# Attention scores from normalised rows and folded weights: one projection fewer in a two-layer graph kernel

## The chip, the cores and the metric

The kernel runs on one core of a Trainium2 chip. The metric is device time in microseconds of one execution. TensorE (PE, its weight loads PEld) multiplies, VectorE is DVE, ScalarE is ACT, GpSimd is POOL, SyncE (SP) issues the DMAs.

## The reference

`x` is 2048 x 256, `adj` 2048 x 2048. Cut to what matters here:

```python
h = maximum(layernorm(x), 0)
q = h @ Wq.T + bq;  k = h @ Wk.T + bk;  v = h @ Wv.T + bv
a = q @ k.T / 16 + adj + adj
x = x + softmax(a) @ v
h = maximum(layernorm(x), 0)
x = x + graph_attention_with_two_mlps(h, adj, ...)     # stages C to F of the kernel
```

## The kernel before

Everything is written out by hand for each engine, with semaphores between them; the order of each engine's instructions is the order of the source. `T` is 16 tiles of 128 rows, `NCH` four blocks of `CH` = 512 rows, `TPC` four tiles in a block, `KC` = 2 halves of the 256 features. Fp32 products that have to be exact are made of three fp32r products: each operand is kept as a head (rounded by ACT when it copies it) and a rest (DVE: value minus head), and `PRODUCTS` multiplies head by head, head by rest and rest by head.

**The prologue** (up to 51 us). For each block `g` DVE takes the row statistics (`row_stats`, lines 1020 to 1025), POOL raises variance + eps to the power -0.5 (line 428), DVE normalises the four tiles (`normalise_rows`, line 1030), and PE transposes them into PSUM banks 4 and 5 (`transpose_h`, line 707). ACT writes the relu as head (`relu_head`, line 506), DVE the rest (`relu_rest`, line 1036), into `hT`. Then come the projections of the block, `NP` = 8 units of six matmuls: two halves of q and two of k (line 726, 512 columns), and v for four tiles (line 729, 256 columns). `PROJ` sets their order, and six PSUM banks (`PROJ_BANKS`) are used in turn: unit `m` waits until unit `m - 6` has been taken out of its bank by ACT (`proj_head`, lines 513 and 516) and by DVE (`proj_rest`, lines 1046 and 1051). PE transposes block `g + 1` after the q and k units of block `g`, so before its v units. All five weight and bias loads count on one semaphore, `weights_in`, for which ACT waits before it rounds the three weight matrices (line 499).

POOL adds `bv` to the rows of `x_sb` (`bv_added`, line 434) and after that copies the q columns of tiles 0 and 1 into `qcur` (`copy_q`, line 439). PE forms a small product of the second layer, `wTbd` by `vbd` (line 737), when all projections are through.

**Stage B** (51 to 275 us), a loop over the 16 tiles: PE makes the scores of tile `k` (line 747, `qcur` by `khl`, 24 matmuls of 512 columns), DVE adds twice the adjacency and takes the maximum (lines 1088, 1093, 1095), ACT the exponential (line 528). PE transposes the probabilities of tile `k - 1` (line 756), ACT and DVE split them, and PE multiplies them with `vhl` (`attend`, line 774): for each row tile a matmul of 512 columns (v's head and rest side by side) and one of 256. Division, residual, the second layer norm and its projection (line 790, fp32, which the trace shows as two passes for one instruction) follow, a tile later.

The later stages (graph attention, two MLPs, batch norms) are not touched by the change.

## Time and profile before

| | |
|---|---|
| median of 3 runs (lowest, highest) | 772.82 us (771.46, 773.14) |
| the profiled execution | 774.9 us |
| its span, first to last instruction | 773.1 us |
| PE busy | 714.3 us (92%) |
| DVE busy | 583.0 us (75%) |
| ACT busy | 442.6 us (57%) |
| POOL busy | 168.6 us (22%) |

The span is what the trace covers; the execution's own time lies 1.8 us above it. The busy time of a group is the union of its instructions; since matmuls overlap, the mean duration of one (mean ns) is longer than the spacing between two. In the chain of waits a group's time is that spacing times the count, because each instruction counts there only until the next one takes over.

### The profile page before, as it was taken

How to read it: one execution, taken by the hardware profiler on the slowest of the kernel's cores; microseconds unless marked ns; L12 is line 12 of the kernel's file. 1: busy time of each engine (PE TensorE's matmuls, PEld its weight loads, DVE VectorE, ACT ScalarE, POOL GpSimd, SP SyncE). 2: the span in 40 equal slices, each digit the busy share in tenths (PEclk: the TensorE clock that was granted, in tenths of full speed). 3: DMA queues.
4: the chain of work that ended last, by engine and by line, in shares of the span. 5: the costliest groups of instructions: out<-in, count | busy, mean ns of one | idle time of the engine just before them, and what ended most of it. 6: DMA issues, size and time to landing. Idle time of an engine off the chain costs nothing.

```text
span 773.1 us, 18840 instructions
## 1 busy us (share of the span) xinstructions
PE 714.3 (92%) x7174; PEld 623.7 (81%) x7174; DVE 583.0 (75%) x994; ACT 442.6 (57%) x565; POOL 168.6 (22%) x181
## 2 busy tenths in 40 slices
PE   7999999999999858998899989998899899999995
PEld 6888888888888747877777777777786799999994
DVE  6959887887888668999999999999986534343336
ACT  3534433334343379999999999999964411111112
POOL 1510000000100025444444444444420000000000
PEclk9999999999999987999999999999999999999999
DMA  8005354443634504777677766776639599999913
GB/s 272 1 1 214 114 181 145 154 172 111 214 109 163 171 20 190 299 313 290 273 294 294 281 271 278 292 296 273 271 116 407 226 425 426 425 426 428 429 68 109
DMA packets 30645, 182.47 MB, mean 236 GB/s; under 512 B 3600, under 2 KB 9104, under 8 KB 9104
## 3 DMA queue, kind: packets, MB, share of 16 engines
q1 hardware_dynamic: 30608, 181.95, 59.7%
q8 instruction: 26, 0.43, 0.2%
q14 instruction: 11, 0.09, 0.0%
HBM read 100.15 MB, written 81.79 MB: 235 GB/s over the span
## 4 chain that ended last, share of the span: by engine, by line
PE 41%; issue 32%; DVE 14%; POOL 8%; DVEq 2%; ACT 1%; DMA 1%; SPq 0%; POOLq 0%
PE banks L774 11%; PE banks L747 9%; POOL eb L466 8%; DVE att L1193 7%; PE banks L862 7%; PE banks L756 4%; PE bank L747 3%; DVE eb L1185 2%; PE banks L726 2%; PE banks L929 1%; PE banks L875 1%; PE banks L729 1%; PE banks L790 1%; DMA bvb<-in_bv 1%; DVE hmax L1185 1%
## 5 line engine op out<-in xcount | busy, mean ns | idle before, releaser
L1185 DVE CUSTOM_DVE_ANT_0 eb<-eb,adjt 128x2048 f32<-128x2048 f32 x64 | 146.7, 2292 | 20.2 <-POOL eb L466 19.6
L466 POOL TENSOR_SCALAR eb<-eb 128x2048 f32<-128x2048 f32 x64 | 121.9, 1904 | 162.3 <-DVE hmax L1185 156.1
L592 ACT ACTIVATE eb<-eb,hneg 128x2048 f32<-128x2048 f32 x64 | 128.4, 2006 | 7.2 <-POOL hneg L470 3.2
L588 ACT ACTIVATE eb<-f2b,fnat 128x2048 f32<-128x2048 f32 x64 | 127.3, 1992 | 0.3 <-PE banks L862 0.2
L862 PE MATMUL banks<-ident,eb 128*128 128x128 f32 x768 | 100.4, 282 | 27.7 <-DVE att L1193 26.0
L875 PE MATMUL banks<-att,xw 128*64 128x128 f32 x2048 | 125.7, 276 | 0.0
L862 PEld LDWEIGHTS banks<-ident,eb 128*128 128x128 f32 x768 | 85.1, 143 | 42.5 <-DVE att L1193 42.5
L875 PEld LDWEIGHTS banks<-att,xw 128*64 128x64 f32 x2048 | 110.5, 137 | 10.6 <-issue 10.6
L1193 DVE COPY att<-banks 128x1536 f32<-128x1536 f32 x64 | 112.2, 1754 | 2.9 <-PE banks L862 2.9
L774 PE MATMUL banks<-vhl,att_hl 128*128 128x512 f32 (+1 forms) x512 | 102.8, 348 | 0.0
L535 ACT ACTIVATE att_hl<-banks 128x512 fp32r<-128x512 f32 x64 | 38.4, 600 | 103.3 <-PE banks L756 102.0
L774 PEld LDWEIGHTS banks<-vhl,att_hl 128*128 128x128 f32 x512 | 81.0, 191 | 11.2 <-DVE att_hl L1103 0.2
L747 PE MATMUL banks<-khl,qcur 128*128 128x512 f32 x288 | 72.4, 396 | 0.0
L1103 DVE TENSOR_TENSOR att_hl<-banks,att_hl 128x512 fp32r<-128x512 f32 x64 | 44.2, 691 | 25.1 <-ACT att_hl L535 24.6
L747 PEld LDWEIGHTS banks<-khl,qcur 128*128 128x128 f32 x288 | 53.0, 188 | 10.8
L957 PE MATMUL banks<-ring,emb 128*64 128x128 f32 x960 | 55.7, 274 | 0.0
L957 PE MATMUL bank<-ring,emb 128*64 128x128 f32 x960 | 55.7, 274 | 0.0
L957 PEld LDWEIGHTS banks<-ring,emb 128*64 128x64 f32 x960 | 52.1, 137 | 1.8
L957 PEld LDWEIGHTS bank<-ring,emb 128*64 128x64 f32 x960 | 52.1, 137 | 1.7
L862 PE MATMUL bank<-ident,eb 128*128 128x128 f32 x256 | 43.0, 292 | 9.2 <-ACT eb L592 9.2
L666 ACT ACTIVATE scratch<-banks,vec 128x128 f32<-128x128 f32 x32 | 10.0, 365 | 69.1 <-PE banks L973 69.1
L862 PEld LDWEIGHTS bank<-ident,eb 128*128 128x128 f32 x256 | 27.5, 143 | 20.6 <-issue 19.3
(145 smaller groups left out, 920.0 us busy)
## 6 DMA issues: line engine op xcount, KB each, us to landing
att_dram<-att SPq DMA_DIRECT2D x60, 1024.0 KB, 4.3
ring<-att_dram SPq DMA_DIRECT2D x30, 2048.0 KB, 17.6
adjt<-in_adj SPq DMA_DIRECT2D x16, 1024.0 KB, 6.7
adjm_dram<-msk SPq DMA_DIRECT2D x16, 1024.0 KB, 4.8
adjt<-adjm_dram SPq DMA_DIRECT2D x16, 1024.0 KB, 6.4
x_sb<-in_x SPq DMA_DIRECT2D x4, 512.0 KB, 6.9
out<-ob SPq DMA_DIRECT2D x8, 256.0 KB, 2.4
wqkv<-in_wqT SPq DMA_DIRECT2D x1, 256.0 KB, 3.6
```

The costliest lines, as they stand in the source:

```text
L466: pool.tensor_scalar(eb[:, h], eb[:, h], ABOVE_ONE, 0.5, ALU.add, ALU.mult).then_inc(sig_ready, 1)
L535: act.activation(att_hl[:, 0, g * CH:(g + 1) * CH], bank[4 + g % 2][:], ACT.Copy).then_inc(probsT_head, 1)
L588: act.activation(eb[:, h], f2b[:, h], ACT.Tanh, bias=f1).then_inc(tanh_ready, 1)
L592: act.activation(eb[:, h], eb[:, h], ACT.Exp, bias=hneg[:, b, h:h + 1], accum_out=hsum[:, b, h:h + 1]).then_inc(exp_ready, 1)
L747: last = pe.matmul(bank[n][:], qcur[:, b, a + c], khl[:, z + c, n * CH:(n + 1) * CH], start=(c == 0 and a == z), stop=(c == KC - 1 and a > 0))
L774: last = pe.matmul(pv[:, 0:width], att_hl[:, part, j * P:(j + 1) * P], vhl[:, j, 0:width], start=(g == 0 and n == 0), stop=(g == NCH - 1 a ...
L862: last = pe.transpose(bank[n][:, t * P:(t + 1) * P], eb[:, h, j * P:(j + 1) * P], ident[:])
L875: last = pe.matmul(bank[4 + KC * b + c][m * E:(m + 1) * E, 0:P], xw[:, j, h * E:(h + 1) * E], att[:, h, j * P:(j + 1) * P], start=(j == 0) ...
L957: last = pe.matmul(bank[c][m * E:(m + 1) * E, 0:P], emb[:, j, h * E:(h + 1) * E], src[:, m, j * P:(j + 1) * P], start=(j == 0), stop=(j == ...
L1103: dve.tensor_tensor(att_hl[:, 1, cs], bank[4 + g % 2][:], att_hl[:, 0, cs].bitcast(F32), ALU.subtract).then_inc(probsT_rest, 1)
L1185: dve.tensor_tensor_reduce(eb[:, h], eb[:, h], adjt[:, b], 1.0, -3.0e38, ALU.mult, ALU.max, hmax[:, b, h:h + 1]).then_inc(hmax_ready, 1)
L1193: dve.tensor_copy(att[:, h, CH:4 * CH].rearrange("p (b n) -> p b n", b=3), banks123[:]).then_inc(attB, 1)
```

## The change

The scores are rewritten: q k^T with q = Wq h + bq and k = Wk h + bk becomes h'(Wq^T Wk)h and terms in the biases. So the keys are the rows of relu(layernorm(x)) themselves, and only one projection, by the folded matrix, is made.

- Weights: PE transposes Wq and Wk (8 transposes), ACT copies them out, PE multiplies Wq^T Wk in fp32 (4 matmuls of 256 columns, `fold_weights`), ACT and DVE split the result into `wqk_hl`. `fold_key_bias` (4 matmuls of one column) and `fold_biases` (6 of one column) make the bias terms.
- `relu_head` and `relu_rest` write straight into `khl`; `hT` is gone. The two k units of each block are gone, `NP` is 6, and a block's units run v first, then q. PE transposes the next block after the v units.
- The term of the key bias is two further columns of the v weights (258 columns instead of 256); its sum for each row, `row_shift`, enters the maximum (`row_max`: one more DVE instruction for each tile). `vhl` has rows of 2 x 258 values, of which `attend` reads 2 x 256.
- DVE still normalises block 0; ACT normalises blocks 1 to 3 (`normalise_head`, 4 instructions for a block, with a bias that DVE makes, `normalise_bias`).
- POOL copies the q columns of tiles 0 and 1 after the first block's units, ahead of the `bv` sums. SP issues the loads in another order (`bv` and the first adjacency rows last), each with a semaphore of its own.
- The product of line 737 moves to the start of block 2. Several buffers move down by 256 bytes.

```diff
-        vhl = at("vhl", [P, T, 2 * D], 96, F32R)
...
+        vhl = at("vhl", [P, T, 2, D + 2], 95.75, F32R)
...
-        PROJ = [(which, f) for which in range(2) for f in range(KC)] + [(2, t) for t in range(TPC)]
+        PROJ = [(2, t) for t in range(TPC)] + [(0, f) for f in range(KC)]
...
-                    for n, w in enumerate((wqT, wkT, wvT)):
-                        sp.dma_start(wqkv[:, n], w.rearrange("(c p) d -> p c d", p=P)).then_inc(weights_in, 16)
-                    sp.dma_start(vec[:], cols).then_inc(weights_in, 16)
-                    sp.dma_start(bvb[:], bv.partition_broadcast(P)).then_inc(weights_in, 16)
-            for k in range(2):
-                sp.dma_start(adjt[:, k], adj[k * P:(k + 1) * P, :]).then_inc(adj_in[k], 16)
-
+                    for n, (w, landed) in enumerate(((wqT, wq_in), (wkT, wk_in))):
+                        sp.dma_start(wqkv[:, n], w.rearrange("(c p) d -> p c d", p=P)).then_inc(landed, 16)
+                    sp.dma_start(vec[:], cols).then_inc(vec_in, 16)
+                    sp.dma_start(wqkv[:, 2], wvT.rearrange("(c p) d -> p c d", p=P)).then_inc(wv_in, 16)
...
+            sp.dma_start(bvb[:], bv.partition_broadcast(P)).then_inc(bv_in, 16)
+            for k in range(2):
+                sp.dma_start(adjt[:, k], adj[k * P:(k + 1) * P, :]).then_inc(adj_in[k], 16)
...
-            pool.wait_ge(weights_in, 16 * N_WEIGHT_DMAS)
+            def copy_q(k, b):
+                pool.tensor_copy(qcur[:, b], qhl[:, :, tile_cols(k)]).then_inc(qcur_ready, 1)
+
+            pool.wait_ge(proj_split, NP)
+            copy_q(0, 0)
+            copy_q(1, 1)
+            pool.wait_ge(bv_in, 16)
...
-
-
-            def copy_q(k, b):
-                pool.tensor_copy(qcur[:, b], qhl[:, :, tile_cols(k)]).then_inc(qcur_ready, 1)
-
-            pool.wait_ge(proj_split, NP * NCH - TPC)
-            copy_q(0, 0)
-            copy_q(1, 1)
...
-            act.wait_ge(weights_in, 16 * N_WEIGHT_DMAS)
-            act.activation(bq_s[:], vec[:, BQ], ACT.Copy, scale=1.0 / 32).then_inc(bq_ready, 1)
-            for which in range(3):
-                act.activation(whl[:, which, 0:KC], wqkv[:, which], ACT.Copy,
-                               scale=1.0 / 32 if which == 0 else 1.0).then_inc(w_headed, 1)
+            def normalise_head(g):
+                act.wait_ge(nbias_ready, g)
+                for t in range(TPC * g, TPC * (g + 1)):
+                    act.activation(hn_all[:, t], x_sb[:, t], ACT.Identity, bias=nbias1[:, t:t + 1],
+                                   scale=rstd1[:, t:t + 1]).then_inc(hn_rest_ready, 1)
...
+            act.wait_ge(wqk_done, 1)
+            act.activation(wqk_hl[:, 0:KC], bank[7].rearrange("p (c d) -> p c d", c=KC), ACT.Copy, scale=1.0 / 32
+                           ).then_inc(wqk_headed, 1)
+            act.wait_ge(shift_done, 1)
+            act.activation(qbias[:], bank[3][:, 0:KC], ACT.Copy, scale=1.0 / 32).then_inc(qbias_ready, 1)
+            act.activation(qk_const[:], bank[3][:, KC:KC + 1], ACT.Copy, scale=1.0 / 16).then_inc(qk_const_ready, 1)
+            normalise_head(1)
+            act.wait_ge(qbias_ready, 1)
             for m in range(NP * NCH):
                 proj_head(m)
-                if m % NP == 2 * KC - 1 and m // NP + 1 < NCH:
+                if m % NP == TPC - 1 and m // NP + 1 < NCH:
                     relu_head(m // NP + 1)
+                if m % NP == NP - 1 and m // NP + 2 < NCH:
+                    normalise_head(m // NP + 2)
...
+            def fold_key_bias():
+                pe.wait_ge(nat_ready, 1)
+                pe.wait_ge(vec_in, 16)
+                for c in range(KC):
+                    for a in range(KC):
+                        last = pe.matmul(bank[6][:, c:c + 1], wq_nat[:, a, c * P:(c + 1) * P], vec[:, BK, a:a + 1],
+                                         start=(a == 0), stop=(a == KC - 1))
+                last.then_inc(wc_done, 1)
...
+            def fold_weights():
+                pe.wait_ge(nat_ready, 2)
+                for c in range(KC):
+                    for a in range(KC):
+                        last = pe.matmul(bank[7][:, c * D:(c + 1) * D], wq_nat[:, a, c * P:(c + 1) * P], wk_nat[:, a],
+                                         start=(a == 0), stop=(a == KC - 1))
+                last.then_inc(wqk_done, 1)
...
+            def fold_biases():
+                for e in range(KC):
+                    for a in range(KC):
+                        pe.matmul(bank[3][:, e:e + 1], wk_nat[:, a, e * P:(e + 1) * P], vec[:, BQ, a:a + 1],
+                                  start=(a == 0), stop=(a == KC - 1))
+                for a in range(KC):
+                    last = pe.matmul(bank[3][:, KC:KC + 1], vec[:, BK, a:a + 1].broadcast_to([P, P]),
+                                     vec[:, BQ, a:a + 1], start=(a == 0), stop=(a == KC - 1))
...
             pe.wait_ge(const_ready, 3)
-            keep_warm(18, bank[7])
+            keep_warm(14, bank[7])
+            transpose_weight(0, wq_in)
+            transpose_weight(1, wk_in)
+            fold_key_bias()
+            keep_warm(8, bank[2])
             transpose_h(0)
-            keep_warm(8, bank[7])
-            pe.wait_ge(w_split, 3)
+            fold_weights()
+            fold_biases()
+            keep_warm(6, bank[2])
+            pe.wait_ge(w_split, 1)
+            pe.wait_ge(wc_split, 1)
...
                 if m % NP == 0:
                     pe.wait_ge(hT_split, KC * (g + 1))
+                if m == 3:
+                    pe.wait_ge(qbias_ready, 1)
+                    pe.wait_ge(qk_const_ready, 1)
+                if m == TPC:
+                    pe.wait_ge(wqk_split, 1)
+                if m == 2 * NP:
+                    pe.wait_ge(heads_in, 16 * 3 * H)
+                    for c in range(KC):
+                        last = pe.matmul(bank[4][:, 4 * c:4 * c + 4], wTbd[:, c], vbd[:, c])
+                    last.then_inc(wv_done, 1)
                 wait(pe, proj_split, m - 5)
                 for n, (a, z) in enumerate(PRODUCTS):
                     for c in range(KC):
                         if which < 2:
-                            w, h = whl[:, which, KC * a + c, f * P:(f + 1) * P], hT[:, g % 2, KC * z + c]
+                            w, h = wqk_hl[:, KC * a + c, f * P:(f + 1) * P], khl[:, KC * z + c, g * CH:(g + 1) * CH]
                             last = pe.matmul(dst, w, h, start=(n == c == 0), stop=(n == 2 and c == KC - 1))
                         else:
-                            h, w = hT[:, g % 2, KC * a + c, f * P:(f + 1) * P], whl[:, 2, KC * z + c]
-                            last = pe.matmul(dst[:, 0:D], h, w, start=(n == c == 0), stop=(n == 2 and c == KC - 1))
+                            j = TPC * g + f
+                            h, w = khl[:, KC * a + c, j * P:(j + 1) * P], wv_hl[:, KC * z + c]
+                            last = pe.matmul(dst[:, 0:D + 2], h, w, start=(n == c == 0), stop=(n == 2 and c == KC - 1))
                 last.then_inc(proj_done, 1)
-                if m % NP == 2 * KC - 1 and g + 1 < NCH:
+                if m % NP == TPC - 1 and g + 1 < NCH:
                     transpose_h(g + 1)
 
-            pe.wait_ge(heads_in, 16 * 3 * H)
             pe.wait_ge(proj_split, NP * NCH)
-            for c in range(KC):
-                last = pe.matmul(bank[7][:, 4 * c:4 * c + 4], wTbd[:, c], vbd[:, c])
-            last.then_inc(wv_done, 1)
...
-                    last = pe.matmul(pv[:, 0:width], att_hl[:, part, j * P:(j + 1) * P], vhl[:, j, 0:width],
+                    last = pe.matmul(pv[:, 0:width], att_hl[:, part, j * P:(j + 1) * P], vhl[:, j, 0:2 - part, 0:D],
...
-                    dve.scalar_tensor_tensor(hT[:, g % 2, KC + c], bank[4 + c][:], 0.0,
-                                             hT[:, g % 2, c].bitcast(F32), ALU.max, ALU.subtract
-                                             ).then_inc(hT_split, 1)
+                    dve.scalar_tensor_tensor(khl[:, KC + c, cs], bank[4 + c][:], 0.0, khl[:, c, cs].bitcast(F32),
+                                             ALU.max, ALU.subtract).then_inc(hT_split, 1)
...
+            def normalise_bias(g):
+                gs = slice(TPC * g, TPC * (g + 1))
+                dve.wait_ge(ln1_rstd, g + 1)
+                dve.scalar_tensor_tensor(nbias1[:, gs], mv1[:, gs, 0], -1.0, rstd1[:, gs], ALU.mult, ALU.mult
+                                         ).then_inc(nbias_ready, 1)
...
-            normalise_rows(1)
+            dve.wait_ge(wqk_headed, 1)
+            dve.scalar_tensor_tensor(wqk_hl[:, KC:2 * KC], bank[7].rearrange("p (c d) -> p c d", c=KC), 1.0 / 32,
+                                     wqk_hl[:, 0:KC].bitcast(F32), ALU.mult, ALU.subtract).then_inc(wqk_split, 1)
+            normalise_bias(1)
+            dve.wait_ge(qbias_ready, 1)
             for m in range(NP * NCH):
                 g = m // NP
+                if m % NP == TPC and g + 1 < NCH:
+                    relu_rest(g + 1)
                 proj_rest(m)
                 if m % NP == 0 and g + 2 < NCH:
                     row_stats(g + 2)
-                if m % NP == 2 * KC - 1 and g + 1 < NCH:
-                    relu_rest(g + 1)
-                if m % NP == NP - 1 and g + 2 < NCH:
-                    normalise_rows(g + 2)
-            dve.wait_ge(heads_in, 16 * 3 * H)
...
-            dve.wait_ge(bv_added, NCH)
-
+                if m % NP == TPC - 1 and g + 2 < NCH:
+                    normalise_bias(g + 2)
+                if m == 2 * NP:
+                    dve.wait_ge(wv_done, 1)
+                    dve.tensor_scalar(wx[:, :, P:P + 4], bank[4][:, 0:4 * KC].rearrange("p (c k) -> p c k", c=KC),
+                                      0.5, None, ALU.mult).then_inc(wx_ready, 1)
+            dve.wait_ge(qk_const_ready, 1)
+            dve.wait_ge(proj_split, NP * NCH)
+            dve.scalar_tensor_tensor(row_shift[:], vhl[:, :, 0, D].bitcast(F32), qk_const[:],
+                                     vhl[:, :, 1, D].bitcast(F32), ALU.add, ALU.add).then_inc(row_shift_ready, 1)
...
+                shift = row_shift[:, tile_row(k)]
                 dve.tensor_reduce(rmax[:, b:b + 1], cmax[:, b], AX_X, ALU.max).then_inc(rmax_ready, 1)
                 dve.wait_ge(rmax_ready, k + 1)
-                dve.tensor_scalar(negm[:, b:b + 1], rmax[:, b:b + 1], -1.0, None, ALU.mult
-                                  ).then_inc(negm_ready, 1)
+                dve.tensor_scalar(nmax[:, b:b + 1], rmax[:, b:b + 1], shift, -1.0, ALU.add, ALU.mult
+                                  ).then_inc(nmax_ready, 1)
+                dve.wait_ge(nmax_ready, k + 1)
+                dve.tensor_tensor(negm[:, b:b + 1], nmax[:, b:b + 1], shift, ALU.add).then_inc(negm_ready, 1)
```

How the change moves instructions, at three places. In these rows 128x512 and the like are the partitions by elements of the result.

TensorE, before: from the start to the first units of block 1.

```order
L696 MATMUL banks<-ident 128x128 x18
L707 MATMUL banks<-ident,hn_all 128x128 x8
L696 MATMUL banks<-ident 128x128 x8
L726 MATMUL bank<-hT,whl 128x512 x6
L726 MATMUL banks<-hT,whl 128x512 x18
L707 MATMUL banks<-ident,hn_all 128x128 x8
L729 MATMUL banks<-whl,hT 128x256 x12
L729 MATMUL bank<-whl,hT 128x256 x6
L729 MATMUL banks<-whl,hT 128x256 x6
L726 MATMUL banks<-hT,whl 128x512 x24
```

And with the change:

```order
L740 MATMUL banks<-ident 128x128 x14
L764 MATMUL bank<-ident,wqkv 128x128 x4
L764 MATMUL banks<-ident,wqkv 128x128 x4
L773 MATMUL banks<-vec,wq_nat 128x1 x4
L740 MATMUL banks<-ident 128x128 x8
L756 MATMUL banks<-ident,hn_all 128x128 x8
L781 MATMUL banks<-wk_nat,wq_nat 128x256 x4
L788 MATMUL banks<-vec,wk_nat 128x1 x4
L791 MATMUL banks<-vec 128x1 x2
L740 MATMUL banks<-ident 128x128 x6
L831 MATMUL bank<-wv_hl,khl 128x258 x6
L831 MATMUL banks<-wv_hl,khl 128x258 x18
```

Between the start and the first projection stand 22 new instructions of the folding; the first units are v's, and a block has 24 matmuls of 258 columns and 12 of 512 instead of 24 of 256 and 24 of 512.

VectorE in the prologue, before: block 0's rest, block 1's statistics and normalising, and the units of block 0.

```order
L1036 SCALAR_TENSOR_TENSOR hT<-banks,hT 128x512 x2
L1020 BN_STATS bnst<-x_sb 128x6 x4
L1023 BN_AGGR mv<-bnst 128x2 x4
L1025 TENSOR_SCALAR veps<-mv 128x4
L1030 TENSOR_SCALAR hn_all<-x_sb,mv,rstd 128x256 x4
L1046 SCALAR_TENSOR_TENSOR qhl<-bank,bq_s,qhl 128x512
L1020 BN_STATS bnst<-x_sb 128x6 x4
```

And with the change, the same stretch up to the rest of block 1:

```order
L1133 SCALAR_TENSOR_TENSOR khl<-banks,khl 128x512 x2
L1116 BN_STATS bnst<-x_sb 128x6 x4
L1119 BN_AGGR mv<-bnst 128x2 x4
L1121 TENSOR_SCALAR veps<-mv 128x4
L1168 SCALAR_TENSOR_TENSOR wqk_hl<-banks,wqk_hl 128x512
L1153 SCALAR_TENSOR_TENSOR nbias<-mv,rstd 128x4
L1147 TENSOR_TENSOR vhl<-bank,vhl 128x258
L1116 BN_STATS bnst<-x_sb 128x6 x4
L1119 BN_AGGR mv<-bnst 128x2 x4
L1121 TENSOR_SCALAR veps<-mv 128x4
L1147 TENSOR_TENSOR vhl<-banks,vhl 128x258 x3
L1153 SCALAR_TENSOR_TENSOR nbias<-mv,rstd 128x4
```

The four normalising instructions have left DVE, and the split of the folded weights and a small bias stand there; the rest of block 1's rows comes behind statistics of block 2 and four v rests, and no longer behind four q and k rests.

GpSimd, before:

```order
L428 TENSOR_TENSOR rstd<-veps,neg_half 128x4 x4
L434 TENSOR_TENSOR x_sb<-x_sb,bvb 128x1024 x4
L439 COPY qcur<-qhl 128x512 x4
```

And with the change:

```order
L450 TENSOR_TENSOR rstd<-veps,neg_half 128x4 x4
L453 COPY qcur<-qhl 128x512 x2
L465 TENSOR_TENSOR x_sb<-x_sb,bvb 128x1024 x4
L453 COPY qcur<-qhl 128x512 x2
```

Two of the copies now stand ahead of the four additions.

## Rows read from the trace of the kernel before

**Rows 1.** Busy time by stretch: PE, PEld, DVE, ACT, POOL, then granted clock, DMA share.
```profile
0.00:51.00 51.00, 44.13 (x253) 39.12 (x253) 38.41 (x95) 23.93 (x45) 16.06 (x20) 1.00 0.31 104
51.00:100.00 49.00, 49.00 (x271) 41.87 (x271) 39.55 (x82) 16.94 (x26) 3.95 (x7) 1.00 0.40 145
```

**Rows 2.** Chain of waits, third and fourth block of rows.
```profile
37.67 0.87 PE banks L707 x8
38.54 2.88 PE banks L729 x24
...
42.80 4.08 PE banks L726 x18
```

**Rows 3.** Chain of waits, end of the prologue: start us, us, what.
```profile
49.79 0.39 ACT vhl L516
50.21 0.44 DVE vhl L1051
50.78 0.58 PE banks L737 x4
51.36 1.50 PE bank L747 x6
```

**Rows 4.** Timeline of TensorE, opening: start us, us, line, what, count.
```profile
2.12 4.10 PE L696 MATMUL banks<-ident 128*128 128x128 f32 x18 [2.12 <-POOL ident L422]
8.83 1.97 PE L707 MATMUL banks<-ident,hn_all 128*128 128x128 f32 x8 [2.61 <-DVE hn_all L1030]
...
12.87 1.39 PE L726 MATMUL bank<-hT,whl 128*128 128x512 f32 x5 [0.76 <-DVE hT L1036]
```

**Rows 5.** PE groups of 3 to 4 us, then 11.4 to 12.2 us: busy, mean ns.
```profile
L696 PE MATMUL banks<-ident 128*128 128x128 f32 x7 | 1.7, 421 | 0.0
...
L696 PE MATMUL banks<-ident 128*128 128x128 f32 x6 | 1.1, 332 | 0.0
```

**Rows 6.** Line 707's weight loads: duration ns min/median/max, first and last start.
```profile
L707 PEld LDWEIGHTS banks<-ident,hn_all x32: 138/140/231, 8.8 to 38.2; 128*128 128x128 f32 x32
```

**Rows 7.** Issue of the key weights (start, us) and their landing (last number, us).
```profile
1.77 0.46 SPq L315 DMA_DIRECT2D wqkv<-in_wkT  x1
...
wqkv<-in_wkT SPq DMA_DIRECT2D x1, 256.0 KB, 4.1
```

**Rows 8.** One 132-column fp32 pass in stage B, chain of waits.
```profile
123.56 0.45 PE banks L790 x4
```

**Rows 9.** 512-column fp32 passes of the encoder MLP, chain of waits.
```profile
591.36 5.15 PE banks L929 x12
```

**Rows 10.** Groups of ACT, DVE and POOL, 0 to 51 us: busy us, mean ns.
```profile
L516 ACT ACTIVATE vhl<-banks 128x256 fp32r<-128x256 f32 x13 | 5.0, 385 | 3.4 <-PE banks L729 3.3
L513 ACT ACTIVATE khl<-banks,vec 128x512 fp32r<-128x512 f32 x7 | 4.8, 690 | 4.7 <-PE banks L726 4.7
L506 ACT ACTIVATE hT<-banks 128x512 fp32r<-128x512 f32 x8 | 4.3, 592 | 0.0
...
L1051 DVE TENSOR_TENSOR vhl<-banks,vhl 128x256 fp32r<-128x256 f32 x13 | 5.2, 419 | 1.0 <-ACT vhl L516 0.9
...
L434 POOL TENSOR_TENSOR x_sb<-x_sb,bvb 128x1024 f32<-128x1024 f32 x4 | 9.6, 2429 | 0.9 <-DVE hn_all L1030 0.9
```

**Rows 11.** Chain of waits in the opening: row statistics, power.
```profile
11.52 1.20 DVE hT L1036 x2
12.72 1.31 DVE bnst L1020 x4
...
14.60 1.02 POOL rstd L428
```

**Rows 12.** Timeline of stage B, one tile: new maximum, and the exponential.
```profile
131.09 0.15 DVE L1095 TENSOR_SCALAR negm<-rmax 128x1 f32<-128x1 f32 x1
...
134.91 2.00 ACT L528 ACTIVATE sc<-sc,negm 128x2048 f32<-128x2048 f32 x1
```

**Rows 13.** Attention matmuls of 512 columns, 76 to 245 us: busy, mean ns.
```profile
L774 PE MATMUL banks<-vhl,att_hl 128*128 128x512 f32 x207 | 61.9, 411 | 0.0
```

126 lines of the change are left out of this document (87 added, 39 removed).

## The prediction

> **What bounds the kernel now.** First the busy time by stretch [rows 1]: in the prologue, the first 51 us, TensorE is busy for 44.13 us, and from 51 us on it has no gap. So a microsecond taken off the prologue is a microsecond off the whole, unless stage B starts in another state. Next the chain of waits there. In a block of rows it lies on TensorE alone: eight transposes in 0.87 us, 24 v matmuls in 2.88, 18 q and k matmuls in 4.08 [rows 2]. That makes 0.109, 0.120 and 0.227 us for one, and 0.72 us for a unit of v, 1.36 for one of q or k. At the end of the prologue the chain leaves TensorE for ACT's 0.39 and DVE's 0.44 us, returns for the product of line 737 (0.58), and the scores begin at 51.36 [rows 3]. The last group starts when the last v unit ends, some 1.0 us before line 737. TensorE's first projection begins at 12.87 [rows 4].
>
> **The change, part by part.** I build the time at which the scores begin, and compare it with 51.36.
>
> *The opening.* Before, 18 warm-up transposes take 4.10 us from 2.12 on, 0.228 each [rows 4]. In the same engine's later stretches one takes 0.109 [rows 2]; so the opening runs at the low level of the clock, 1.2 GHz, although the granted clock of the prologue reads 1.00 [rows 1]. The durations fall from 421 ns at 3 to 4 us to a mean of 332 at 11.4 to 12.2 us [rows 5], and line 707's weight loads from 231 to 140 ns [rows 6]. With the change: 14 warm-ups end at 5.3. The key weights are there at 1.77 + 4.1 = 5.9 [rows 7], the query weights before that, so 8 weight transposes end at about 7.1. `fold_key_bias` has 4 fp32 instructions, each of two passes. A pass with few columns is priced by line 790, 4 passes in 0.45 us, 0.112 each [rows 8], or by the slow 0.228: 0.9 or 1.8 us. The 8 warm-ups cost the same 0.9 or 1.8. I take the middle of the two for both together, since TensorE now works without the pause that it had from 6.2 to 8.8 [rows 4]: 9.8. Then transposes of block 0, fast, 0.87: 10.6. `fold_weights` has 8 passes of 256 columns; 12 passes of 512 take 5.15 us, 0.43 each [rows 9], so half of that, 0.215: 1.7 us. `fold_biases`, 12 short passes at 0.112: 1.3. Six warm-ups: 0.65. The first v unit starts at 14.3, **1.4 us later** than the first unit before.
>
> *Block 0 and its queues.* DVE finishes the rest of block 0 at about 12.1 (transposes done 10.6, two ACT copies of 0.59 [rows 10] that start half way, two rests of 0.6 [rows 11]). Statistics up to POOL's power take 14.60 - 12.72 = 1.88 us and the power 1.02 [rows 11]: 15.0; the folded weights' rest (0.7) hides beside the power. The small bias 0.2: 15.2. ACT's four normalising instructions aren't in the trace; the nearest row is its 256-element copy, 385 ns [rows 10], so 1.55: 16.8. The lower bound is a little less (no PSUM operand), the upper the 592 ns of a 512-element copy, 0.8 us more. ACT then takes out the v units from 16.8 on. DVE gets the first at 17.2, has it at 17.6 (0.42 [rows 10]), does block 2's statistics (19.5), three more v rests (20.6), the bias (20.8) and the rest of block 1: **22.0**. TensorE is through with four v units (2.9, the two extra columns of 258 add under 1%), transposes (0.9) and two q units (2.7) at 20.8. It waits 1.2 us for DVE. This wait is late next: DVE's statistics, which before lay beside four long q and k units.
>
> *Blocks 1 to 3.* DVE from 22.0: two q rests 1.4, v rest 0.4, statistics 1.9, three v rests 1.05, bias 0.2, rest 1.25: 28.2. TensorE: 2.9 + 0.9 + 2.7 = 6.5: 28.5, so no wait. Block 2 has no statistics left; it costs the product of line 737, about 0.5, moved here, and 6.5: 35.5. The normalising of block 3 is done on ACT by 31, a microsecond before its transposes. Block 3: 5.6, 41.1. The last unit is now a q unit, taken out in 0.69 [rows 10] plus about 0.75 where v took 0.39 plus 0.44 [rows 3]; with the same small gaps 1.65 us: 42.75. The q and k units of the middle blocks came somewhat slower than 1.36; I add 0.3 for the eight q units left. **Scores begin at 43.05, that is 8.3 us earlier.** As a check from the other side: 48 matmuls of 0.227 are removed, 10.9 us; 1.4 goes to the opening, 1.2 to the wait in block 0; small changes cancel.
>
> *What costs nothing.* POOL's two q copies stand ahead of the four additions of 2.43 us [rows 10]; they follow block 3's power, at about 27, so the additions run from about 28 to 38 beside the projections, and are due only at 43. Were they late, their excess would come onto the start of the second tile. The adjacency rows, now issued behind 12 small loads, are wanted at 44.7. In stage B DVE has one more tiny instruction a tile, 0.15 us [rows 12]; the new maximum is there at 131.24 and the exponential, behind ACT's copies, starts at 134.91, so 3.7 us cover it (without that cover 0.2 us a tile, 3 in all). The extra wait also holds back the DVE instruction behind it, the rest of a block of probabilities, which TensorE wants about a microsecond later.
>
> *What has no row.* The 256 wide attention matmuls now read `vhl` in two runs of 256 values with a pitch of 258. Lower bound nothing, since the run is dense. Upper bound, by the nearest rows: two matmuls of 256 take 0.240 us where one of 512 takes 0.227 [rows 2], 13 ns, 3.3 us in all. I take nothing, as the stream inside one instruction doesn't restart; 3.3 stays for the range.
>
> The profiled execution took 774.9 us, 2.1 above the median of the runs shown. 774.9 - 8.3 = 766.6; on the median, 772.8 - 8.3 = **764.5 us**.
>
> **Rivals.** *A: the clock stays low until the first v unit.* For it: the old opening was slow for its first 4.1 us of work [rows 4]. Against: TensorE now has no pause. Price: 8.9 after the key bias, 10.7 after the warm-ups, 12.6 after the transposes, 3.4 for the folded weights, 2.7 for the biases, 1.4 for warm-ups: 20.1. Four v units, transposes and two q units: 26.6 in place of 22.0, so 4.6 us are lost and **769.1** is left. In this trace the fall of the durations came in a stretch that held warm-up transposes only [rows 5], so transposes did not keep the clock down. The Trainium skill (TensorE: Matmul & The Clock Gate, Part 4: PE-mode transpose) says that transposes don't count as activity that brings the full clock. By that rule the opening, almost all transposes, would give A's time; by the row it gives the forecast, and the row decides.
>
> *B: TensorE alone paces block 0.* If ACT's normalising and DVE's statistics run ahead, the 1.2 us of waiting vanish: **763.3**. *C: the queues pace block 1 like block 0*, ACT's four instructions at the upper bound, and DVE late by 1.2 us in two blocks more: **766.9**. *D: the strided read stalls, and the kernel is slower.* A matmul of 512 columns lasts 411 ns [rows 13] and follows the last one after 227. If each second run waited out that difference of 184 ns, 256 of them cost 47 us: **812**. It decides from 8.3/256 = 32 ns a matmul on. Against: the q and k matmuls read long rows at no cost, and nothing empties the array inside an instruction. *E: the removal doesn't reach the end*: fold chain, loads or queues are late by 7 us and more, about **772.5**; nothing in [rows 7, 11] speaks for it.
>
> **How the numbers follow.** A measurement of this kernel tells 0.2%, 1.5 us, from no change. Forecast 0.72, A 0.10, B 0.06, C 0.05, D 0.04, E 0.03. The range takes in B with a microsecond less for an early clock (761.8) and reaches C, the 3.3 us of the strided read on part of the matmuls, and all but the last of A: 768.8. Faster: forecast, A, B, C, 0.93; same: E, 0.03; slower: D, 0.04.
>
> **What would show it.** Scores should begin at 42 to 45; the first v unit at 13.5 to 15.5; weight loads of the weight transposes at 231 ns, those of block 0's transposes at 140; one wait of TensorE on the rest of block 1 of about 1.2 us, and none of over 0.5 in blocks 2 and 3. A tile of stage B should take as long as before, with the wide attention matmuls at 411 ns. I am wrong if the tile's time changes, if the first v unit comes after 17, or if every block waits for DVE or ACT.

## The result, and the profile after

| | before | after |
|---|---|---|
| median of the runs (lowest, highest) | 772.98 us (771.46, 773.71), 4 runs | 765.46 us (765.12, 766.80), 4 runs |
| profiled execution, its span | 774.9, 773.1 us | 766.8, 765.0 us |
| scores begin (timeline of TensorE) | 51.22 us | 43.98 us |
| from there to the end of the span | 721.9 us | 721.0 us |

The ratio is 0.9898, with a 95% interval of 0.9879 to 0.9916: 7.5 us faster on the medians, 8.1 on the profiled executions. Of these 8.1, 7.2 lie in the prologue, where the saving was forecast. The other 0.9 lies in the rest of the kernel, which varies by more than that from run to run (see the experiments).

Windows of the changed kernel, with the columns of [rows 1]: the prologue, then the stretch that begins with the scores.

```profile
0.00:44.00 44.00, 37.48 (x245) 33.42 (x245) 27.52 (x79) 24.90 (x52) 15.89 (x20) 1.00 0.38 120
44.00:94.00 50.00, 49.95 (x271) 42.42 (x272) 41.09 (x86) 16.93 (x26) 4.12 (x7) 1.00 0.41 146
```

TensorE works for 37.48 us instead of 44.13 and has no gap from 44 us on, as it had none from 51 on before. Its timeline in the opening answers to [rows 4]:

```profile
2.12 3.25 PE L740 MATMUL banks<-ident 128*128 128x128 f32 x14 [2.12 <-POOL ident L444]
5.16 1.11 PE L764 MATMUL bank<-ident,wqkv 128*128 128x128 f32 x4
7.48 0.66 PE L764 MATMUL banks<-ident,wqkv 128*128 128x128 f32 x4 [1.20 <-DMA wqkv<-in_wkT]
7.97 0.95 PE L773 MATMUL banks<-vec,wq_nat 128*128 128x1 f32 x8
8.78 1.07 PE L740 MATMUL banks<-ident 128*128 128x128 f32 x8
9.69 1.04 PE L756 MATMUL banks<-ident,hn_all 128*128 128x128 f32 x8
10.56 1.89 PE L781 MATMUL banks<-wk_nat,wq_nat 128*128 128x256 f32 x8
...
14.16 0.96 PE L831 MATMUL bank<-wv_hl,khl 128*128 128x258 f32 x6
```

The second four weight transposes wait 1.20 us for Wk (its transfer took 5.66 us, where [rows 7] had 4.1), and the first v unit begins at 14.16. The weight loads of three groups of transposes (duration in ns, shortest, median, longest, then first and last start) answer to [rows 6]:

```profile
L764 PEld LDWEIGHTS bank<-ident,wqkv x4: 183/228/231, 5.2 to 5.6; 128*128 128x128 f32 x4
L764 PEld LDWEIGHTS banks<-ident,wqkv x4: 140/140/142, 7.5 to 7.8; 128*128 128x128 f32 x4
L756 PEld LDWEIGHTS banks<-ident,hn_all x32: 137/140/143, 9.6 to 33.7; 128*128 128x128 f32 x32
```

So by the durations TensorE runs at 1.2 GHz up to 5.6 us and at 2.4 GHz from 7.48 on, and all it had done until then was to transpose. The granted clock of the window reads 1.00 over both. The chain of waits (start us, us, what) in the middle and at the end of the prologue:

```profile
13.69 0.71 PE banks L740 x6
14.40 0.72 PE bank L831 x6
...
15.87 1.57 ACT hn_all L522 x3
...
28.30 1.21 DVE khl L1133 x2
...
29.55 0.61 PE banks L820 x4
...
39.67 2.76 PE banks L827 x12
...
42.46 0.70 ACT qhl L546
...
43.18 0.76 DVE qhl L1142
...
43.98 1.67 PE bank L845 x6
```

In block 0 the chain leaves TensorE for ACT's normalising (line 522), before block 2 it touches DVE's rest of that block (line 1133), and at the end it goes over ACT and DVE to the scores, 1.55 us after the last q unit ends (39.67 + 2.76 = 42.43). TensorE's waits in the first 60 us (us in total, times, longest) say what those visits cost:

```profile
PE bank L845 <- DVE qhl L1142: 1.6, 1, 1.6
...
PE bank L831 <- DVE khl L1133: 1.2, 1, 1.2
PE banks L756 <- ACT hn_all L522: 0.3, 1, 0.3
PE banks L820 <- DVE khl L1133: 0.2, 1, 0.2
```

Last, stage B, where a tile is to cost what it did. The chain there:

```profile
103.09 0.45 PE banks L886 x4
103.54 1.38 PE bank L845 x6
...
116.64 0.45 PE banks L886 x4
```

A tile takes 116.64 - 103.09 = 13.55 us. The same product stands at 123.56 in [rows 8] and at 110.01 a tile ahead of it: 13.55 too. The wide attention matmuls, by form, 54 to 244 us (busy us, mean ns), against 411 ns in [rows 13]:

```profile
L872 PE MATMUL banks<-vhl,att_hl 128*128 128x512 f32 x224 | 66.7, 409 | 0.0
```

### The profile page after: what moved, and what is told of

It reads as the page before. It is cut to its first block, busy times and chain, and to the rows that moved or that the text cites. A ratio compares the mean times of both kernels' runs of the same rounds, so it can differ in the third digit from the quotient of the medians.

```text
span 765.0 us, 18839 instructions
## 1 busy us (share of the span) xinstructions
PE 705.8 (92%) x7164; PEld 616.5 (81%) x7164; DVE 574.1 (75%) x994; ACT 443.4 (58%) x572; POOL 168.4 (22%) x181
## 4 chain that ended last, share of the span: by engine, by line
PE 40%; issue 33%; DVE 14%; POOL 9%; DVEq 2%; ACT 1%; DMA 1%; POOLq 0%; SPq 0%
PE banks L872 11%; PE banks L845 8%; POOL eb L489 8%; DVE att L1307 7%; PE banks L958 7%; PE banks L854 3%; PE bank L845 3%; DVE eb L1299 2%; PE banks L1025 1%; PE banks L971 1%; PE banks L886 1%; DMA wqkv<-in_wkT 1%; PE banks L827 1%; DVE hmax L1299 1%; PE banks L831 1%
## 5 line engine op out<-in xcount | busy, mean ns | idle before, releaser
L872 PEld LDWEIGHTS banks<-vhl,att_hl 128*128 128x128 f32 x512 | 81.6, 191 | 10.9 <-DVE att_hl L1216 0.6
L469 POOL TENSOR_TENSOR rstd<-veps,neg_half 128x1 f32<-128x1 f32 x16 | 8.8, 552 | 160.9 <-DVE veps L1244 160.9
```

Source lines behind the costliest of these rows:

```text
L872: last = pe.matmul(pv[:, 0:width], att_hl[:, part, j * P:(j + 1) * P], vhl[:, j, 0:2 - part, 0:D], start=(g == 0 and n == 0), stop=(g == N ...
```

## The experiments

The prologue is compared by one stretch in each trace: from the start of the first v unit (before the change: the first q unit) to the start of the scores. Before it was 51.22 - 12.87 = 38.35 us, with the change 43.98 - 14.16 = 29.82. The column "transposes" is the time at which block 0's transposes end (10.73 us with the change, 10.80 before), "rest" is the span from the scores to the end. The ratios are to the kernel before on the same chip.

| run | median us | ratio, 95% | transposes | first unit | scores | stretch | rest |
|---|---|---|---|---|---|---|---|
| double q | 775.07 | 1.0008 [0.9992, 1.0024] | 10.00 | 13.43 | 52.86 | 39.43 | 718.5 |
| no fold | 765.57 | 0.9880 [0.9854, 0.9906] | 10.64 | 12.14 | 44.09 | 31.95 | 720.6 |
| DVE normalises | 774.24 | 0.9995 [0.9979, 1.0011] | 10.27 | 13.70 | 50.28 | 36.58 | 722.1 |
| POOL's old order | 767.72 | 0.9908 [0.9883, 0.9934] | 12.48 | 15.91 | 47.35 | 31.44 | 719.3 |
| old row maximum | 766.02 | 0.9901 [0.9875, 0.9928] | 10.06 | 13.49 | 43.30 | 29.81 | 720.4 |
| before, new pitch | 772.41 | 0.9992 [0.9976, 1.0008] | 10.15 | 14.12 | 52.48 | 38.36 | 719.2 |
| natural weights | 766.38 | 0.9910 [0.9889, 0.9931] | 11.77 | 16.21 | 45.50 | 29.29 | 719.3 |
| natural, block 1 on DVE | 767.00 | 0.9916 [0.9896, 0.9936] | 9.95 | 14.67 | 44.01 | 29.34 | 718.8 |
| block 1 on DVE | 765.89 | 0.9911 [0.9885, 0.9936] | 9.76 | 13.19 | 42.51 | 29.32 | 720.4 |
| no warm-ups | 767.87 | 0.9921 [0.9893, 0.9949] | 10.66 | 13.91 | 43.73 | 29.82 | 722.4 |
| statistics early | 762.97 | 0.9893 [0.9864, 0.9921] | 9.77 | 13.20 | 41.42 | 28.22 | 718.9 |
| the change again | 765.51 | 0.9906 [0.9887, 0.9925] | 9.77 | 13.20 | 42.97 | 29.77 | 720.7 |

The medians do not part edits of less than some 2 us: the rest, which no edit of the prologue touches, comes out between 718.5 and 722.4 us, and the first unit between 13.2 and 15.9 us for one and the same opening. The stretch repeats to 0.05 us (29.82, 29.77), so small edits behind the opening are judged by it. An edit of the opening moves the first unit itself, and with it the start of the stretch, so there the start of the scores and the end of block 0's transposes have to be read too. Three parts of the change were not undone by any run: the v units ahead of the q units, the new place of the small product, and the order of the loads.

**The removed matmuls, put back.** Each q unit's six matmuls are issued twice, 48 in all, with the rest of the change in place.

```diff
-                for n, (a, z) in enumerate(PRODUCTS):
+                for n, (a, z) in list(enumerate(PRODUCTS)) * (2 if which < 2 else 1):
```

> The change, with the six matmuls of every q unit issued twice (48 more matmuls of 512 columns, the number that the change removed; the second six overwrite the first, so the result is unchanged). Theory 1, the gain is TensorE's time on the path: 48 x 0.227 = 10.9 us come back, less what hides in block 0's wait of 1.2 us, so 9.5 us: about 775, scores at 53.5. Rival 2, the prologue with the change is paced by VectorE and ScalarE, and the gain came from somewhere else (order, early copies): under 5 us, at most 770.

The stretch grew by 39.43 - 29.82 = 9.6 us and the whole gain went. In the chain of this run blocks 1 and 2 stand on TensorE with no visit to another engine; one pause of 0.26 us follows, at 36.14:

```profile
23.40 0.71 PE bank L831 x6
24.11 2.15 PE banks L831 x18
26.26 1.04 PE banks L756 x8
27.30 5.51 PE banks L827 x24
32.80 0.34 PE banks L820 x4
33.15 0.84 PE bank L831 x6
```

The 48 matmuls are the gain. They are worth 10.9 us of work and 9.6 of time, as expected; with them the waits of 1.2 and 0.2 us in the blocks are gone.

**The folding left out.** Loaded weights are used in the place of folded ones; 22 instructions of TensorE and 8 warm-ups go.

```diff
-            transpose_weight(0, wq_in)
-            transpose_weight(1, wk_in)
-            fold_key_bias()
-            keep_warm(8, bank[2])
             transpose_h(0)
-            fold_weights()
-            fold_biases()
```

> The change without the folding: the 8 weight transposes, fold_key_bias, fold_weights, fold_biases and 8 warm-ups are left out, and the q weights are used in their place (the result is not the reference's). Theory 1, that the queues of block 0 start from the transposes of block 0: these come at 8.6 instead of 9.7, so block 1 starts 1.1 earlier and not 2.2 earlier as the first v unit does; 764.4, scores at 42.9. Rival, the opening is paid in full: first v unit at 12, scores at 41.8, 763.3. Rival, the clock: with the pause back the block 0 transposes are slow (231 ns loads), and nothing is gained.

The first v unit came 2.0 us earlier and the scores 0.1 later, where I had expected them 1.1 us earlier. The third of the written cases came: block 0's transposes began early but ran slow. The timeline shows it, and what followed on POOL, DVE and ACT:

```profile
8.67 1.97 PE L750 MATMUL banks<-ident,hn_all 128*128 128x128 f32 x8 [3.31 <-DVE hn_all L1114]
...
13.87 1.38 POOL L450 TENSOR_TENSOR rstd<-veps,neg_half 128x4 f32<-128x4 f32 x1 [6.67 <-DVE veps L1109]
15.29 0.17 DVE L1141 SCALAR_TENSOR_TENSOR nbias<-mv,rstd 128x4 f32<-128x4 f32 x1 [0.90 <-POOL rstd L450]
15.49 2.07 ACT L522 ACTIVATE hn_all<-x_sb,nbias,rstd 128x256 f32<-128x256 f32 x4 [3.51 <-DVE nbias L1141]
```

ACT starts to normalise block 1 at 15.49, at 15.37 in the changed kernel. That chain runs from the end of block 0's transposes over its rest, the statistics and the power to the bias. The matmuls of the folding stand beside it. The weight transposes and warm-ups stand ahead of it, but without them block 0's transposes begin at 8.67 behind a pause of 3.31 and take 1.97 us, so they end at 10.64; in the changed kernel's trace above it is 9.69 + 1.04 = 10.73.

From the end of those transposes to the scores it takes 33.25 us with the change, 33.20 in its repeat, 33.24 with the old row maximum, 33.07 without warm-ups and 33.45 here, while the stretch from the first v unit is 31.95 here and 29.8 in the others. So in these runs the end doesn't see when the first v unit starts, but when block 0's transposes end. It does see it when that unit comes much later: with natural weights (16.21, 4.4 us behind the transposes) the same count is 33.73.

Is the folding free, then? It costs TensorE some 5 us of work, and leaving it out gained nothing. But the trace above is one with a late Wk. In the repeat of the change Wk's transfer took 4.3 us instead of 5.66, and everything came a microsecond earlier:

```profile
8.73 1.04 PE L756 MATMUL banks<-ident,hn_all 128*128 128x128 f32 x8
...
42.97 1.66 PE L845 MATMUL bank<-khl,qcur 128*128 128x512 f32 x6 [1.56 <-DVE qhl L1142]
```

So what the new opening can cost is the wait for Wk ahead of block 0's transposes. An opening without the folding and with a fast clock was not built: with 1.04 us from 8.67 on, its transposes would end at 9.7, a microsecond ahead of 10.73 and level with the 9.77 of the repeat (an estimate from these rows). The run also has a side effect: its split of the weights reads two SBUF inputs, and POOL's power beside it took 1.38 us instead of 1.01; whether that cost the 0.2 us by which this run's count is longer wasn't tried.

**The normalising, back on DVE.**

```diff
-            normalise_head(1)
...
-                if m % NP == NP - 1 and m // NP + 2 < NCH:
-                    normalise_head(m // NP + 2)
...
-            normalise_bias(1)
+            normalise_rows(1)
...
-                    normalise_bias(g + 2)
+                    normalise_rows(g + 2)
```

> The change with the normalising of blocks 1 to 3 put back on VectorE (tensor_scalar), ScalarE's four instructions and the small bias gone. Theory: VectorE's chain of block 0 is as long (1.4 us more of normalising in block 2's turn, but ScalarE's 2.1 us out of the way), so block 1 starts at 22.6 as now, block 2 0.6 later: 766, within 1 us of the change. Rival (ScalarE's 590 ns instructions are what costs): 1 to 2 us faster than the change. Rival (VectorE is the bound, the move to ScalarE was needed): 2 us or more slower.

A miss: the stretch grew by 6.8 us, and in the medians nothing is left of the gain. One wait holds most of it:

```profile
26.77 6.01 DVE L1123 TENSOR_SCALAR hn_all<-x_sb,mv,rstd 128x256 f32<-128x256 f32 x4
...
27.89 9.42 POOL L465 TENSOR_TENSOR x_sb<-x_sb,bvb 128x1024 f32<-128x1024 f32 x4
...
34.03 1.01 PE L817 MATMUL banks<-vbd,wTbd 128*128 128x4 f32 x4 [5.27 <-DVE khl L1130]
...
34.90 1.64 PE L828 MATMUL bank<-wv_hl,khl 128*128 128x258 f32 x6
```

Four normalising instructions take 6.01 us beside GpSimd, and 1.38 in the opening of the same design, where GpSimd is idle. The first two stand beside the copies and take 1.30 us together; the third ends at 30.43 and the fourth at 32.78, each just after one of the additions (27.89 + 2.39 = 30.28, and 27.89 + 4.72 = 32.61). TensorE then stands for 5.27 us, and its next unit takes 1.64 us instead of 0.96. The kernel before had this collision too (3.76 us from 32.99 on, line 1030), beside its longer blocks. In the changed kernel ACT's normalising instructions run beside the additions too, and last 590 ns there as elsewhere. The Trainium skill (SBUF — State Buffer, Who interferes with whom) says that VectorE in a two-port mode, which a `tensor_scalar` like this one can enter, and GpSimd lock a shared pair of ports against each other, a whole instruction at a time, and that ACT never waits for anyone. The rows agree.

**POOL's additions ahead of its copies**, as before the change.

```diff
-            pool.wait_ge(proj_split, NP)
-            copy_q(0, 0)
-            copy_q(1, 1)
             pool.wait_ge(bv_in, 16)
...
+            pool.wait_ge(proj_split, NP)
+            copy_q(0, 0)
+            copy_q(1, 1)
```

> The change with GpSimd's order put back: four additions ahead of the two q copies. Theory: the additions end at about 38, the copies at 39.5, and the scores wait for the last q rest at 43.9 anyway; no difference (within 0.3 us). Rival: the copies are late, scores begin after 44.5.

The second miss: 1.6 us more in the stretch (31.44). The copies are not late (38.62 us, wanted at 47). It is the small bias for block 3:

```profile
29.27 9.41 POOL L462 TENSOR_TENSOR x_sb<-x_sb,bvb 128x1024 f32<-128x1024 f32 x4
29.33 2.34 DVE L1153 SCALAR_TENSOR_TENSOR nbias<-mv,rstd 128x4 f32<-128x4 f32 x1
...
32.92 0.61 PE L820 MATMUL banks<-vbd,wTbd 128*128 128x4 f32 x4 [1.94 <-DVE khl L1133]
```

It has four values for each partition and takes 0.16 us elsewhere; here it starts 0.06 us after an addition and ends with it, and the rest of block 2 (line 1133) is queued behind it. In the changed kernel the two copies stand in that place, and the bias beside them takes 0.55. The Trainium skill (SBUF — State Buffer, Who interferes with whom) also says that an instruction of VectorE with two SBUF inputs contends with a GpSimd instruction that reads SBUF; this one has two. The rows agree. The run's first unit came late as well (15.91, behind a wait of 1.7 us for Wk), and so did block 0's transposes (12.48); the stretch leaves both out.

**The third instruction in the row maximum, taken out**, and with it the key bias in the maximum.

```diff
-                dve.tensor_scalar(nmax[:, b:b + 1], rmax[:, b:b + 1], shift, -1.0, ALU.add, ALU.mult
...
+                dve.tensor_scalar(negm[:, b:b + 1], rmax[:, b:b + 1], -1.0, None, ALU.mult
+                                  ).then_inc(negm_ready, 1)
```

> The change with the old two-instruction maximum (the key bias's sum for a row is left out of the exponent's shift). Theory: VectorE's third small instruction is covered by 3.7 us in each tile; ratio to before 0.990 as the change, tiles of 13.54 us. Rival: 0.2 us a tile were paid, 3 us less, 0.986.

A tile took 13.54 us (13.55 with the change) and the stretch 29.81. It was free.

**The kernel before with the new layout of v alone**: `vhl` with rows of 2 x 258, and the buffers moved by 256 bytes.

```diff
-        vhl = at("vhl", [P, T, 2 * D], 96, F32R)
+        vhl = at("vhl", [P, T, 2, D + 2], 95.75, F32R)
...
-                    last = pe.matmul(pv[:, 0:width], att_hl[:, part, j * P:(j + 1) * P], vhl[:, j, 0:width],
+                    last = pe.matmul(pv[:, 0:width], att_hl[:, part, j * P:(j + 1) * P], vhl[:, j, 0:2 - part, 0:D],
```

> The kernel before with the change's layout only: v's rows with a pitch of 258 values, read in two runs by the wide attention matmuls, and the buffers 256 bytes lower. Theory: no difference, 1.000, wide matmuls at 411 ns. Rival: 13 ns for each of 256, 3.3 us, 1.004; the extreme rival 47 us, 1.06.

```profile
L774 PE MATMUL banks<-vhl,att_hl 128*128 128x512 f32 x205 | 61.0, 409 | 0.0
```

409 ns, where [rows 13] had 411, and 0.9992 on the medians. Rival D has no price.

**Weights loaded as they are**, so that nothing has to be transposed or copied out for the folding.

```diff
-            transpose_weight(0, wq_in)
-            transpose_weight(1, wk_in)
...
-        "wqT": a["L0_gnn_Wq"].T,
-        "wkT": a["L0_gnn_Wk"].T,
+        "wqT": a["L0_gnn_Wq"],
+        "wkT": a["L0_gnn_Wk"],
```

> The change with Wq and Wk handed over untransposed and loaded where they are used, so that the 8 weight transposes and ScalarE's two copies are gone. Theory (block 0's queues run from the end of its transposes): these come 0.9 to 1.1 us earlier, and so does all of the prologue; 0.9885. Rival (as the run without the folding: the chain through GpSimd's power does not move, since the clock is then low in the transposes): no difference, 0.990.

A miss: less work in the opening made it later, the first v unit at 16.21. TensorE waited 1.1 us for the bias columns, block 0's transposes took 1.91 us (1.2 GHz) instead of 1.04, and the folding behind them still took 2.94 us instead of 1.89. **With four warm-ups fewer and block 1 normalised by DVE**:

> As the run with untransposed weights, four warm-ups fewer, and block 1 (alone) normalised by VectorE, at a time when GpSimd does nothing else. Theory: block 1's tiles are ready at 15.6 instead of 17.4 and ScalarE takes the v units out at once; block 1 of the projections starts at 20.3 instead of 22.6 and scores at 41.6; 0.987. Rival (the queues catch up in block 1, where statistics, power and bias follow each other again): 1 us is left, 0.9885.

Blocks 0 and 1 began at 14.67 and 21.30, and block 2 with its product at 29.60; block 0 lost its wait, and block 1 got one of 1.5 us for DVE's rest of block 2. The scores came at 44.01, not at the expected 41.6: block 0's transposes ended at 9.95, but the folding behind them took 3.23 us instead of 1.89, so the first v unit was late. **Block 1 on DVE alone**, with the transposed weights, tells it without the late opening:

> The change with block 1 alone normalised by VectorE (GpSimd idle then); blocks 2 and 3 stay on ScalarE. Theory (ScalarE's four instructions of 590 ns stand ahead of its v copies and set block 0's pace): block 1 of the projections starts 1.4 us earlier, scores 1.2 to 1.5 us earlier; 0.988. Rival: VectorE's 1.4 us for normalising eat it up, 0.990.

Block 0 took 20.25 - 13.19 = 7.06 us instead of 8.43, and block 1, up to the product, 28.09 - 20.25 = 7.84 instead of 6.96. Block 1 began 1.4 us sooner, as expected, but 0.9 of it was lost again: ACT's normalising of block 2 now stood ahead of the v copies of block 1, DVE waited 1.43 us for the first of them, and its statistics of block 3 stand behind that. The stretch is 0.5 us shorter, where 1.2 to 1.5 had been expected.

**No warm-up transposes at all** (14, 8 and 6 taken out).

> The change without its 14, 8 and 6 warm-up transposes. Theory (as the trace shows, a stretch of transposes alone raised the clock): without them the weight and block 0 transposes run with 231 ns loads, the folding at half speed up to about 13, and the first v unit comes near 16 instead of 14.2; scores 1 to 2 us later. Rival (transposes do nothing for the clock): the same durations as in the change, and the first v unit no later.

```profile
8.69 1.97 PE L756 MATMUL banks<-ident,hn_all 128*128 128x128 f32 x8
10.45 2.37 PE L781 MATMUL banks<-wk_nat,wq_nat 128*128 128x256 f32 x8
```

Without them block 0's transposes and the folding are slow (1.97 for 1.04 and 2.37 for 1.89 us). So warm-ups, which are transposes, do bring the clock up. The first v unit came at 13.91, where I had expected it near 16. Beside the changed kernel's first trace the end hardly moves: there Wk landed at 7.43 us, here at 5.8, and block 0's transposes end at 10.66 against 10.73. Beside the repeat, in which Wk was as early as here (6.1), they end 0.9 us later and the scores begin 0.8 later (43.73 against 42.97). So the warm-ups are worth something under a microsecond when the weights are early; the medians can't tell it.

**Statistics ahead of their turn.** On top of "block 1 on DVE", the statistics of block 2 come right after block 1's normalising, and those of block 3 a block earlier.

```diff
             normalise_rows(1)
+            row_stats(2)
...
+                if m == NP:
+                    row_stats(3)
                 proj_rest(m)
-                if m % NP == 0 and g + 2 < NCH:
-                    row_stats(g + 2)
```

> The change with block 1 normalised by VectorE, and the statistics of blocks 2 and 3 ahead of the first v rest of their turn (block 2's in VectorE's idle time behind the normalising). Theory (the waits of blocks 0 and 1 come from ScalarE's and VectorE's order: ScalarE's four normalising instructions stand ahead of v copies, and the statistics wait behind the first v rest): TensorE then waits under 0.4 us for either in any block, and from the first v unit to the scores it takes 27.5 us instead of 29.8; ratio 0.987 to 0.988 if the rest of the kernel takes as long. Rival: another queue takes the wait's place and 29 us or more remain.

TensorE's waits from 0 to 46 us, complete from the weights on:

```profile
PE bank L844 <- DVE qhl L1141: 1.6, 1, 1.6
PE banks L755 <- issue: 0.3, 1, 0.3
PE banks L763 <- DMA wqkv<-in_wkT: 0.2, 1, 0.2
```

No block waits for DVE or ACT. The stretch is 28.22 us, 1.6 shorter than with the change, and the scores begin at 41.42. I had asked for 27.5: blocks 0 and 1 took 6.85 and 6.63 us (13.20, 20.05, and the product at 26.68 in its timeline), not 6.5, and 0.3 us of pause stand in block 2. The median, 762.97, is 2.5 us under **the change again**, measured on the same chip:

> The changed kernel once more, unaltered, beside the last experiment. Theory of two stretches that vary by themselves: the time from the start to the first v unit (13.2 to 15.9 us in the runs with this opening, by the landing of the weights and the clock), and the time from the scores on (718.5 to 722.4 us over all runs, by the clock around the end of stage B); from the first v unit to the scores it must be 29.8 us to within 0.3. Ratio 0.990.

Its stretch, 29.77, repeats the first one. The intervals of the two ratios overlap, so the medians alone don't settle that "statistics early" is the faster kernel; the 1.6 us of the stretch are shown by the traces, the other microsecond lies in the rest.

## Why the prediction came out as it did

The forecast was 764.5 us within 761.8 to 768.8; 765.46 was measured. The scores begin 7.4 us earlier by the chain of waits, from which the forecast counted (51.36 to 43.98), and 7.2 by the timeline; 8.3 were forecast. By its steps, in us:

| step | forecast | measured |
|---|---|---|
| Wk has landed | 5.9 | 7.43 (1.77 + 5.66) |
| first v unit | 14.3 | 14.16 |
| block 0, to block 1 | 7.7 | 8.43 |
| block 1, to the product | 6.5 | 6.96 |
| block 2 with the product | 7.0 | 7.10 |
| block 3 | 5.6 | 5.78 |
| tail, with 0.3 for the q units | 1.95 | 1.55 |
| scores begin | 43.05 | 43.98 |

*The bound: right.* TensorE paced the prologue, and 48 matmuls put back cost 9.6 us. From the first unit to the scores the traces account for all of it: TensorE's time outside its waits falls by 10.3 us (38.35 less waits of 1.39, against 29.82 less waits of 3.19), and the waits grow by 1.8. The waits with the change are 0.30, 1.18, 0.15 and the tail's 1.56; before they were 0.36 and 1.03. That is 8.5 us, as measured. The 48 matmuls are 10.9; the other 0.6 us came back in small gaps and the wider v units, which I did not part.

*The opening: right in the sum, by two errors that cancel.* Wk landed 1.5 us late: its transfer takes 4.2 to 5.8 us in the runs with the same opening. The clock was high earlier than I let it be, at 7.48 us, so that the key bias and the 8 warm-ups, which I had priced half way between two levels, ran fast. And the 1.4 us by which the first v unit comes later were not the cost I took them for. The folding left out brought that unit 2 us forward and the scores not at all. What reaches the end is when block 0's transposes are over, 10.73 us in place of the 10.80 of [rows 4] (8.83 + 1.97): the opening costs nothing there, and what follows is set by the queues of block 0. It was also luck which execution was profiled: in the repeat Wk was early, the transposes ended at 9.77 and the scores began at 42.97, almost the forecast's 43.05, with an opening 0.9 us shorter and blocks as long as in the first trace.

*Block 0: the wait was forecast at 1.2 and is 1.2, but the block is 0.73 longer.* One of ACT's normalising instructions lasts 590 ns, not 385, and four of them took 2.08 us, not 1.55. They began at 15.37 (forecast 15.2), ended at 17.45 (16.8), and the late 0.65 goes through DVE's queue to block 1 at 22.59 (22.0). The nearest row was the copy of the same size, and I named its upper neighbour, 592 ns, as the bound; the duration sits on that bound, and since the four overlap a little they cost 0.5 us more than forecast, not 0.8. Part of its price shows as TensorE's 0.3 us of waiting for line 522.

*Blocks 1 to 3: right that none waits for long, a little small in size.* Block 2 without its product takes 6.63 us (30.02 to 36.65), not 6.5. Block 1 begins behind a wait and ends at one, and takes 6.8 besides that second wait of 0.15. There the bias for block 3 takes 0.55 us beside POOL's copies instead of 0.16.

*What costs nothing: half right, and half by luck.* The strided read and the third instruction are free as said. The two parts that I set at nothing on GpSimd and did not cost on ACT are conditions of the gain: with the old order of GpSimd 1.6 us go, and with DVE normalising 6.8 go. The sum was right since the change has both; the reason was not in it. I asked when the copies are due, and not what runs on DVE beside the additions, though the profile before had the collision in one row (3.76 us where 1.38 is usual).

*The rivals.* A (clock low until the first v unit) is refuted by the weight loads of 140 ns at 7.5 us, behind nothing but transposes, and by the run without warm-ups. The Trainium skill's rule (TensorE: Matmul & The Clock Gate, Part 4: PE-mode transpose) would have given its 769.1; the trace of this kernel disagrees, and decides. B (TensorE alone paces block 0) did not happen; "statistics early" had to be built for it. C was half there: ACT near the upper bound, but DVE late by 0.2 in block 1 only (its 766.9 priced the two further waits of 1.2 us and left out ACT's 0.8). D and E are excluded by the layout run and by the scores' start.

*Left open.* The rest of the kernel varies by 3.9 us between runs, and part of that is settled by one place. At the end of stage B TensorE pauses for DVE's normalising of the last tile, and what follows is slow or fast. With the change:

```profile
255.98 0.60 PE L880 MATMUL banks<-ident,scratch 128*128 128x128 f32 x2 [2.55 <-DVE scratch L1249]
256.23 2.91 PE L872 MATMUL banks<-vhl,att_hl 128*128 128x512 f32 x8
```

and with the statistics early:

```profile
253.37 0.44 PE L879 MATMUL banks<-ident,scratch 128*128 128x128 f32 x2 [2.55 <-DVE scratch L1249]
253.56 1.64 PE L871 MATMUL banks<-vhl,att_hl 128*128 128x512 f32 x8
```

Eight wide matmuls after the same pause take 2.91 us in the one and 1.64 in the other. Five traces have 1.64 there, a granted clock of 1.00 in the 17 us around it, and rests of 718.5 to 719.3 us. Nine have 1.84 to 2.91, a clock of 0.90, and rests of 719.2 to 722.4. What decides between the two, and the spread within the nine, wasn't tried.

## What to carry to other kernels

Before you price a removed product at its full time, find the next queue in line: here 10.9 us of matmuls gave 8.5, as ACT's and DVE's work for the next block became visible, and moving the statistics ahead gave 1.6 more. An idle-looking engine can still set the pace through a shared port: look at what VectorE reads beside each long GpSimd instruction, also for instructions of four values. And new work costs nothing only if the chain that ends last does not run through it: ask what the next block waits for, not only when the first unit starts. (Here the scores began 33.1 to 33.5 us after block 0's transposes ended, with the folding, without it and without warm-ups.) And before you call an edit of an opening free, compare more than one trace: here the landing of one weight moved the scores by a microsecond between two executions of the same kernel.

## What the runs showed of the hardware

- A VectorE instruction of 128 x 4 values with two SBUF inputs took 2.34 us beside a GpSimd addition of 2.35, 0.55 beside GpSimd's copies, and 0.16 alone.
- ACT's `Identity` with a scale and a bias for each partition took 587 to 606 ns for 128 x 256 values from SBUF, and four in a row 2.08 us; its plain copy of 256 values from PSUM takes 385 [rows 10].
- The clock rose behind transposes alone: loads of 228 ns at 5.2 us and of 140 at 7.5, after warm-ups and weight transposes only. Slow durations stood behind pauses of 2.61 us [rows 4], 3.31 (no fold) and 5.27 (DVE normalises, where a v unit took 1.64 instead of 0.96). But the length of the pause does not tell it alone: behind the 1.20 us before 7.48 TensorE ran fast, and behind 1.06 (natural weights) slow, up to the end of block 0's transposes at 11.77.
- A matmul with one result column costs 0.10 to 0.11 us a pass: 8 in 0.79 us (line 788), 4 in 0.45 (line 791).
